# Attention scores on two row halves of TensorE, and one subtraction moved from VectorE to GpSimd

### Which function is being tuned?

```python
# x: (8, 256, 512), ctx: (8, 256, 512); 32 query heads, 8 key/value groups, head size 16
q = layernorm(x) @ Wq.T ; k = ctx @ Wk.T ; v = ctx @ Wv.T       # k, v: 8 groups x 16
score = einsum('bhqd,bhkd->bhqk', q, repeat(k, 4)) / sqrt(16)
o = einsum('bhqk,bhkd->bhqd', softmax(score), repeat(v, 4))
x = x + tanh(g_x) * (o @ Wfc.T + bfc)
h = layernorm(x)
x = x + tanh(g_f) * (mlp(h, shared 2048) + top2_weight(h) * mlp(h, routed 256))
```

### What was edited?

The two key groups of a chunk are put on contraction rows 0 to 49 and 64 to 113 (they shared rows 0 to 65, on separate columns), and the products of the two groups are issued in turn as pairs. The rows of zeros between the parts and the maximum are gone. The row maxima use three banks (two before), the maxima's transpose goes into the bank of the value products (it had its own), the split attention results have one buffer for each batch, and the order of the filling work is new. The low part of the split results is made by GpSimd in all blocks but the last. A query chunk is read by four DMAs (three before), in pieces of 1 KB.

```diff
-SM = P // 2 + 1
+SM = 3 * DH
 MROW = SM
 ST = MROW + 1
+ROWS = P // 2
...
-        STB, OTB, TPB, PJ = bank[2:4], bank[4], bank[5], bank[6:8]
+        STB, OTB, PJ = bank[2:4], bank[4], bank[6:8]
...
-        def sm_banks(n):
-
-            return 4 if isinstance(n, int) and n < 2 else 2
+        def sm_bank(n, s, u):
+
+            return bank[u % 4] if isinstance(n, int) and n < 2 else bank[(0, 1, 5)[(UNITS * s + u) % 3]]
...
-                for row, part in ((0, 0), (DH, 0), (2 * DH, 1)):
-                    src = q_scr[part, tb, c, :, bb * S:(bb + 1) * S].rearrange("(h d) q -> d h q", d=DH)
-                    sp.dma_start(r(q_st[row:row + DH, c, :, :]), src).then_inc(q_rd[c], 16)
+                for e in range(2):
+                    at, rows, tok = e * ROWS, slice(e * ROWS, (e + 1) * ROWS), slice(bb * S, (bb + 1) * S)
+                    sp.dma_start(r(q_st[at:at + 2 * DH, c, :, :]),
+                                 q_scr[tb, c, rows, :, tok].rearrange("(h d) a q -> (d a) h q", d=DH)).then_inc(q_rd[c], 16)
+                    sp.dma_start(r(q_st[at + 2 * DH:at + 3 * DH, c, :, :]),
+                                 q_scr[tb, c, rows, 0, tok].rearrange("(h d) q -> d h q", d=DH)).then_inc(q_rd[c], 16)
...
+            def a_low(n, c, bb):
+                pool.wait_ge(a_hi, n + 1)
+                g.tensor_tensor(a_split[False][bb][:, c, :], aT[:, c % 2, :], a_split[True][bb][:, c, :].bitcast(f32),
+                                ALU.subtract).then_inc(a_lo, 1)
...
+                    if not (first and s == 0):
+                        a_low(n - 1, (s - 1) % CHUNKS, (s - 1) % STEPS // CHUNKS)
...
-            def sm_unit(n, u, bb, c):
-
-                qt, g2, half = u // 2 % 2, u // 4, u % 2
-                banks = sm_banks(n)
-                if not (isinstance(n, int) and n == 0 and u < banks):
-                    pe.wait_ge(max_ok, UNITS * n + u + 1 - banks)
+            def sm_pair(n, s, v, bb, c):
+
+
+
+                qt, half = v // 2, v % 2
+                if isinstance(n, int) and n < 2:
+                    if UNITS * n + 2 * v >= 4:
+                        pe.wait_ge(max_ok, UNITS * n + 2 * v - 2)
+                else:
+                    pe.wait_ge(max_ok, UNITS * n + 2 * v - (0 if s == 0 and v == 0 else 1))
                 for j in range(2):
-                    h = g2 * RH + half * 2 + j
-                    last = mm(bank[u % banks][:, j * S:(j + 1) * S], q_st[0:SM, c, h, qt * P:(qt + 1) * P],
-                              k_st[0:SM, bb, 2 * c + g2, :], start=True, stop=True)
-                last.then_inc(sm_full, 1)
-
-            def st_unit(n, u, bb, c):
-
-                g2, kt, half = u // 4, u // 2 % 2, u % 2
-                if not (isinstance(n, int) and n == 0 and u < 2):
-                    pe.wait_ge(exp_ok, UNITS * n + u - 1)
-                h = g2 * RH + half * 2
-                mm(STB[u % 2][:, :], k_st[0:ST, bb, 2 * c + g2, kt * P:(kt + 1) * P], q_st[0:ST, c, h:h + 2, :],
-                   start=True, stop=True).then_inc(st_full, 1)
+                    for e in range(2):
+                        rows = slice(e * ROWS, e * ROWS + SM)
+                        last = mm(sm_bank(n, s, 2 * v + e)[:, j * S:(j + 1) * S],
+                                  q_st[rows, c, 2 * half + j, qt * P:(qt + 1) * P], k_st[rows, bb, c, :],
+                                  start=True, stop=True)
+                        if j == 1:
+                            last.then_inc(sm_full[e], 1)
+
+            def st_pair(n, v, bb, c):
+
+                kt, half = v // 2, v % 2
+                if isinstance(n, int) and n == 0 and v == 0:
+                    pe.wait_ge(max_ok, 2 * UNITS)
+                else:
+                    pe.wait_ge(exp_ok, UNITS * n + 2 * v)
+                for e in range(2):
+                    rows = slice(e * ROWS, e * ROWS + ST)
+                    mm(STB[e][:, :], k_st[rows, bb, c, kt * P:(kt + 1) * P], q_st[rows, c, 2 * half:2 * half + 2, :],
+                       start=True, stop=True).then_inc(st_full[e], 1)
...
             def mt_job(n, par):
+
                 pe.wait_ge(max_ok, UNITS * n + UNITS)
-                tr(TPB[0:16, 0:P], mcol[:, par, :]).then_inc(mt_tr, 1)
+                if not (isinstance(n, int) and n < 2):
+                    pe.wait_ge(ob_ok, n - 1)
+                tr(OTB[0:16, 0:P], mcol[:, par, :]).then_inc(mt_tr, 1)
...
-                    for u in range(UNITS):
+                    for v in range(UNITS // 2):
                         if look:
-                            if u == 0:
-                                pe.wait_ge(q_rd[ce], 48 * (2 * te + be + 1))
-                                pe.wait_ge(k_rd[be], 48 * (te + 1))
-                            sm_unit(n + 2, u, be, ce)
-                        if u == 0:
+                            if v == 0:
+                                pe.wait_ge(q_rd[ce], 64 * (2 * te + be + 1))
+                                pe.wait_ge(k_rd[be], 64 * (te + 1))
+                            sm_pair(n + 2, e % STEPS, v, be, ce)
+                        if v == 0:
                             pe.wait_ge(m_rd, 32 * (n + 1))
-                        st_unit(n, u, bb, c)
-                        if u == 1 and not (first and s == 0):
+                        st_pair(n, v, bb, c)
+                        if v == 0 and not (first and s == 0):
                             for p in (2, 3):
                                 pv_unit(n - 1, p, (s - 1) % STEPS // CHUNKS, (s - 1) % CHUNKS)
-                        if u == 5:
+                        if v == 2:
                             if c == 0:
                                 pe.wait_ge(vt_cp, 2 * t + bb + 1)
+                            if not last or s + 1 < STEPS:
+                                pe.wait_ge(mt_cp, n + 2)
                             for p in (0, 1):
                                 pv_unit(n, p, bb, c)
-                        if u == 2 and (not last or s + 1 < STEPS):
+                        if v == 1 and (not last or s + 1 < STEPS):
                             pe.wait_ge(mt_cp, n + 1)
-                            if last and 2 <= s <= 5:
-                                pe.wait_ge(x2_cp, 2 * (s - 1))
                             mt_job(n + 1, (s + 1) % 2)
```

More of the change, by code:

```diff
@@ L21 @@
 UNITS = 8
-CONSTS = 2
-SM = P // 2 + 1
+CONSTS = 1
+SM = 3 * DH
 MROW = SM
 ST = MROW + 1
+ROWS = P // 2
 VW = 32
@@ L287, in write_k, with read_q @@
                 sp.wait_ge(k_lo, tb + 1)
-                sp.dma_start(k_scr[0, tb, :, :], r(kx_h[:, :])).then_inc(k_wr, 16)
-                sp.dma_start(k_scr[1, tb, :, :], r(kx_l[:, :])).then_inc(k_wr, 16)
+                for part in range(2):
+                    sp.dma_start(k_scr[tb, :, part, :], r(kx_h[:, :])).then_inc(k_wr, 16)
+                sp.dma_start(kl_scr[tb, :, :], r(kx_l[:, :])).then_inc(kl_wr, 16)
+            def read_q(tb, bb, c, n, fresh):
+                if not fresh:
+                    scored(n)
+                sp.wait_ge(q_wr[c], 32 * (tb + 1))
+                for e in range(2):
[4 more added lines that the diff above has]
+                                 q_scr[tb, c, rows, 0, tok].rearrange("(h d) q -> d h q", d=DH)).then_inc(q_rd[c], 16)
@@ L291, in read_k @@
             def read_k(tb, bb):
+                tok = slice(bb * S, (bb + 1) * S)
                 sp.wait_ge(k_wr, 32 * (tb + 1))
-                for row, part in ((0, 0), (DH, 1), (2 * DH, 0)):
-                    src = k_scr[part, tb, :, bb * S:(bb + 1) * S].rearrange("(g d) s -> d g s", d=DH)
-                    sp.dma_start(r(k_st[row:row + DH, bb, :, :]), src).then_inc(k_rd[bb], 16)
+                for e in range(2):
+                    at = e * ROWS
+                    sp.dma_start(r(k_st[at:at + 2 * DH, bb, :, :]),
+                                 k_scr[tb, :, :, tok].rearrange("(c e d) a q -> e (d a) c q", e=2, d=DH)[e]).then_inc(k_rd[bb], 16)
@@ L338, in body @@
                     n = STEPS * t + s
-                    if s + 3 < STEPS or not last and s != 6:
+                    if s + 3 < STEPS or not last:
                         e = s + 3
@@ L342, in body @@
                         read_q(tb, e % STEPS // CHUNKS, e % CHUNKS, n, first and s == 0)
[L343 to L348, removed]
+                    if s in (0, 2) and not last:
+                        load_cx(t + 1, s)
+                        load_cx(t + 1, s + 1)
+                    if s == 4 and not last:
+                        write_k(t + 1)
                     if not last or s + 1 < STEPS:
@@ L541, in split_gu @@
             def split_gu(G, f):
-                if isinstance(G, int) and G < 2:
-                    pool.wait_ge(st_full, UNITS * (N - 2) if G == 0 else UNITS * N)
-                else:
+                if is_at(G, 1):
+                    pool.wait_ge(st_full[0], UNITS // 2 * N)
+                    pool.wait_ge(st_full[1], UNITS // 2 * N)
+                if not (isinstance(G, int) and G < 2):
```

(191 more changed lines are left out.)

338 lines of the change are left out of this document (118 added, 220 removed).

### What did one profiled run look like?

The page is one execution under the profiler, slowest core; times in us unless marked ns, Lnnn a source line. Parts: engine busy times, 40 slices in busy tenths (PEclk is TensorE's granted clock), DMA queues, the critical chain, the costliest instruction groups (busy, mean ns, idle before and its releaser), DMA issues.

```text
span 957.0 us, 14873 instructions
## 1 busy us (share of the span) xinstructions
PE 915.7 (96%) x4896; PEld 708.0 (74%) x4896; DVE 647.7 (68%) x1083; ACT 344.2 (36%) x637; POOL 487.1 (51%) x485
## 2 busy tenths in 40 slices
PE   4699999998999999999999999999999999999998
PEld 3566666776677666588888888887688888888887
DVE  6567878778877788576565665667766655666566
ACT  5156556546655477422112221135322111221111
POOL 4201301200130259878667966675588666786650
PEclk9758999899999799999999999999999999999999
DMA  7862435234443421212111211111321111111102
GB/s 274 166 170 59 95 101 89 71 86 95 78 109 77 88 37 19 74 60 67 45 55 55 66 44 44 56 54 44 110 67 49 63 44 46 64 48 61 44 1 88
DMA packets 42346, 70.83 MB, mean 74 GB/s; under 512 B 5312, under 2 KB 21184, under 8 KB 42048
## 3 DMA queue, kind: packets, MB, share of 16 engines
q1 hardware_dynamic: 42304, 70.29, 27.4%
HBM read 55.33 MB, written 14.68 MB: 73 GB/s over the span
## 4 chain that ended last, share of the span: by engine, by line
PE 73%; issue 17%; DVE 4%; DMA 2%; POOL 2%; ACT 2%; SPq 0%; POOLq 0%; DVEq 0%; ACTq 0%
PE bank L1241 21%; PE bank L1243 20%; PE bank L1242 20%; PE bank L1316 4%; PE bank L1296 3%; PE bank L1306 3%; PE bank L1246 1%; POOL xa L461 1%; DMA q_scr<-qx_l 1%; POOL cx_l L430 1%; PE bank L1565 1%; DMA wfc_raw<-wfc 1%; DVE x_l L1206 1%; DVE mcol L887 1%; DMA xa<-x 1%
## 5 line engine op out<-in xcount | busy, mean ns | idle before, releaser
L887 DVE TENSOR_REDUCE mcol<-bank 128x2 f32<-128x512 f32 x256 | 170.4, 679 | 59.2 <-PE bank L1296 58.4
L1241 PE MATMUL bank<-x_l,w_h 128*128 128x512 f32 x504 | 197.3, 391 | 2.8 <-DVE u L1077 2.6
L740 ACT ACTIVATE probs<-bank 128x512 f32<-128x512 f32 x256 | 150.7, 595 | 133.0 <-PE bank L1306 132.1
L1243 PE MATMUL bank<-x_h,w_h 128*128 128x512 f32 x504 | 196.2, 389 | 0.0
L1242 PE MATMUL bank<-x_h,w_l 128*128 128x512 f32 x504 | 196.2, 389 | 0.0
L595 ACT ACTIVATE hT_h<-bank 128x512 fp32r<-128x512 f32 x72 | 43.2, 600 | 360.4 <-DVE bank L1179 351.4
L551 POOL TENSOR_TENSOR w_l<-raw,w_h 128x512 fp32r<-128x512 f32 (+1 forms) x144 | 162.3, 1160 | 2.9
L1089 DVE SCALAR_TENSOR_TENSOR xa<-bank,tgf,xa 128x512 f32<-128x512 f32 x128 | 96.1, 751 | 77.7 <-PE bank L1243 77.6
L1296 PEld LDWEIGHTS bank<-k_st,q_st 65*128 65x128 f32 x512 | 97.2, 210 | 45.1 <-DVE mcol L887 16.8
L1296 PE MATMUL bank<-k_st,q_st 65*128 65x256 f32 x512 | 118.2, 321 | 12.0 <-DMA q_st<-q_scr 7.8
L430 POOL TENSOR_TENSOR cx_l<-cx_raw,cx_h 128x512 fp32r<-128x512 f32 x12 | 15.6, 1299 | 201.1 <-ACT cx_h L595 201.1
(11 more groups left out here) (148 smaller groups left out, 1377.5 us busy)
## 6 DMA issues: line engine op xcount, KB each, us to landing
raw<-w_gu SPq DMA_DIRECT2D x36, 512.0 KB, 3.3
q_st<-q_scr SPq DMA_DIRECT2D x96, 128.0 KB, 3.8
dnraw<-w_dn SPq DMA_DIRECT2D x36, 256.0 KB, 2.7
xa<-x SPq DMA_DIRECT2D x4, 1024.0 KB, 7.4
cx_raw<-ctxT SPq DMA_DIRECT2D x16, 256.0 KB, 3.5
q_scr<-qx_h SPq DMA_DIRECT2D x16, 256.0 KB, 2.1
q_scr<-qx_l SPq DMA_DIRECT2D x16, 256.0 KB, 2.3
out<-xa SPq DMA_DIRECT2D x16, 256.0 KB, 2.0
```

The lines of the kernel that those rows point to most:

```text
L740: nc.scalar.activation(probs[:, p, 2 * (u % 2):2 * (u % 2) + 2, :], STB[u % 2][:, :].rearrange("p (r q) -> p r q", r=2), ACT.Exp, scale=fl ...
L887: v.tensor_reduce(mcol[:, par, at:at + 2], bank[u % sm_banks(n)][:, :].rearrange("p (r k) -> p r k", r=2), AX.X, ALU.max).then_inc(max_ok, 1)
L1241: mm(out, a_h, b_l, start=start, stop=False, skip_group_check=onto)
L1243: return mm(out, a_h, b_h, start=False, stop=stop, skip_group_check=onto)
```

### How fast was the old version?

| what | before |
|---|---|
| time, median of 3 runs | 953.48 us (946.77 to 955.45) |
| time of the profiled execution | 958.83 us |
| span of its records | 957.0 us |
| mean granted TensorE clock | 0.968 |
| TensorE products busy | 915.7 us (96%) |
| VectorE busy | 647.7 us (68%) |
| ScalarE busy | 344.2 us (36%) |
| GpSimd busy | 487.1 us (51%) |

### What was predicted before the run?

TensorE was taken to bound the attention loop: 1.5 us saved by overlap less 0.3 us for new waits gives 1.2 us x 32 steps = 38 us, feed-forward unchanged; forecast 915 us, range 890 to 942.

### Did it help?

The edit saved 4.3% of the run time.

The changed kernel takes 910.64 us (median of 10 runs, 908.98 to 917.05) against 952.76 us (median of 10 runs, 946.77 to 955.45). The ratio is 0.9574, 95% interval 0.9549 to 0.9599: 42.1 us less.

A forecast was written before the change was run, and what follows sets the result against it.

The forecast's parts named there:

- the overlap: Attention loop, score and row-maximum products: pairs on two row halves run side by side, at most 1.9 us per step, taken as 1.5.
- TensorE bounds the loop: Attention loop: TensorE is the bound where the change acts, busy 10.3 us per step, with a new step of 9.1 us.
- VectorE, named as second: Attention loop: VectorE busy 8.4 us per step, 7.8 after losing a 0.55 us subtraction, not catching TensorE at once.
- the sixteen value products: Attention loop: 16 small tiles take 1.00 us instead of 1.92, read as real but not perfect overlap.
- New waits: Attention loop: score pairs wait for both earlier exponentials and the maxima's transpose shares the value bank; 0.3 us per step taken back.
- The other side: Row halves run one after the other, saving nil, new waits 0.3 us and more per step: about 965 us; slower given 0.06.
- the query reads: Query reads: they move the same bytes; no gain or loss given.

### Why was the prediction right?

The prediction was 915 us, range 890 to 942, with faster by over 1% at 0.85; 910.64 us was measured. The total is right, in part by luck: the overlap brought less than half of what the prediction took for it, and the rest of the rewritten loop and the clock, for which it had a loss or nothing, made up for it.

**The main cause.** The kernel gained 42.1 us. About half of it is the two row halves at work side by side: with all score products back over all rows, and everything else of the change kept, it took 931.66 us, so the halves are worth 21.0 us (18 to 19 us between executions granted the same clock). With both products of a pair on the same half it took 968.09 us, more than the kernel before. The other half, 20.7 us, came with the rest of the rewritten loop. There TensorE waited less and was granted more clock; which of the two brought how much is an estimate, since no run separates them.

**TensorE bounds the loop.** Right. VectorE, named as second at 8.4 us per step and 7.8 us without the subtraction, had room for that subtraction: with the subtraction put back on it the kernel took 911.62 us.

**The overlap, taken as 1.5 us per step of at most 1.9.** This is the mis-sized step. The overlap itself is complete: maximum products and scores of a pair take 0.66 us, of which 0.21 us is the change of array shape into and out of the halves; the remaining 0.45 us is about half of the 0.94 us they needed over all rows, 0.49 us saved per pair and 2.0 us per step. The Trainium skill ("TensorEngine Tiling (Array Packing)", Theoretical Speedup) gives up to 2x for contractions of 64 rows or fewer; the trace agrees, 0.45 us against 0.94. But every passage between products over all rows, over half the rows and over 32 columns costs about 0.10 us ahead of it and 0.11 us behind it. The next weights are not loaded early there: loads that start 0.23 us ahead of their product when the shape stays start together with it when the shape changes. The Trainium skill says on the same page (Tiling Modes, Key Properties) that a change of tiling mode drains the engine; it gives no price, the trace does, 0.10 and 0.11 us. A pair with projection products on both sides pays 0.42 us and keeps 0.07. A pair followed by the transposed maximum pays 0.31 us and keeps 0.18, since the projection product behind that transpose took 0.32 us before as well. A pair followed by value products, which had their own passage before, pays 0.21 us and keeps 0.28. With one, one and two of these per step the sum is an estimate of 0.81 us, and of 26 us in 32 steps; 21.0 us was measured. The difference is about what TensorE waited more: 11.1 us in the changed kernel, 5.5 us with score products over all rows. With only the scores on halves the kernel took 940.27 us, and with only the maxima on halves 948.52 us: neither gains on 931.66 us without any overlap.

The prediction had a piece of the price before it: the sixteen value products, in 1.00 us where single products would take 1.92, were taken as imperfect overlap in the array. Their four groups of four start at 244.87, 245.11, 245.33 and 245.54 us, and the projection product behind them at 245.87 us. So the last group takes 0.33 us where the one before it takes 0.21, and about 0.1 us of the 1.00 us is the passage. Full overlap at 0.12 us per group would be 0.48 us; why the groups start 0.21 to 0.24 us apart stays open.

**New waits, taken as 0.3 us lost per step.** Wrong in sign. TensorE's waits in and just around the loop went from 14.0 to 11.1 us, and were 5.5 us with score products over all rows: without the halves the rewritten loop waited 8.5 us less than the kernel before, and with them 5.6 us of that came back. The shared bank costs 2.5 us of waiting, but it frees a bank for the maxima: on two banks, with the transpose in its own, the kernel took 917.41 us and waited 18.4 us for maxima.

**What was not in the prediction.** The granted clock. In the loop of the profiled executions it was 0.94 before and 0.98 after, and 1.00 with products over all rows. If a lower clock stretches the loop by its shortfall, that is 338.3 us x 0.06 = 20.3 us against 293.8 us x 0.02 = 5.9 us. The 44.5 us by which the profiled loop became shorter then divide into about 20 us for the halves, 10 us for the other changes in the loop (8.5 us of waits fewer, comparing the kernel before with the run over all rows), and 14 us for the clock. This split is of the two profiled executions, and the clock's part is an estimate; no run changed the clock alone. Over all executions the clock counts for less: those granted 0.981 to 0.985 have a median span of 945.0 us before and 911.5 us after (five of each), so 33.5 of the 42.1 us are there without a difference in the clock.

**The other side.** The strongest objection was that the halves run one after the other, with the time at about 965 us. With both products of a pair forced onto one half the kernel took 968.09 us: the price was near, the condition did not hold.

**GpSimd and the query reads.** The first brings nothing, as 911.62 us against 910.64 shows. The reads moved the same bytes and were not tried by themselves; TensorE waited for one of them once, 1.4 us, in the loop of the changed kernel.

### What carries over to other kernels?

Two products of small contraction on separate row halves of TensorE do run side by side, but each passage to another array shape costs about 0.2 us here, nearly as much as one pair of 512-column products saves. So put all products of one shape next to each other, and next to others that change the shape anyway; where only one kind of score product was split into halves, the split earned nothing. Price a reshaped product from its neighbours' starts, not from its own duration.

### What was not expected of the hardware?

- The cost of a change of shape, about 0.10 us ahead and 0.11 us behind, is not recorded as a wait: the products look busy (0.50 us instead of 0.39), and only the distance between starts and the weight loads show it.
- Two products in a row on the same row half gain nothing over products over all rows: from start to start one maximum product took 0.119 us on one half and 0.120 us over rows 0 to 64 (medians). That four of them took 0.59 us and not 0.48 is the 0.11 us of the first product after a change of shape.
- The granted clock differs between kernels in stretches where TensorE hardly waits, and between executions of one kernel (0.976 to 0.991 in four with all score products over all rows). In the run with both products on one half it was 0.50, the level of 1.2 GHz, from 60 to 90 us with TensorE busy throughout (windows: us, busy time of each engine, clock, DMA share, GB/s):

```profile
core 0: us, PE busy (x) PEld busy (x) DVE busy (x) ACT busy (x) POOL busy (x), PEclk, DMA share, GB/s
60.00:70.00 10.00, 10.00 (x46) 6.13 (x43) 5.61 (x10) 5.06 (x10) 1.27 (x1) 0.50 0.56 182
70.00:80.00 10.00, 10.00 (x49) 5.84 (x51) 5.25 (x10) 5.91 (x13) 1.95 (x2) 0.50 0.02 6
80.00:90.00 10.00, 10.00 (x48) 5.26 (x41) 5.02 (x10) 3.09 (x8) 0.73 (x1) 0.50 0.31 93
```

  In the kernel after it was 1.00 from 60 to 70 us, with TensorE busy 7.99 us, and fell to a mean of 0.83 from 310 to 320 us, behind 10 us with TensorE busy 7.98 us:

```profile
core 0: us, PE busy (x) PEld busy (x) DVE busy (x) ACT busy (x) POOL busy (x), PEclk, DMA share, GB/s
300.00:310.00 10.00, 7.98 (x87) 4.29 (x87) 9.96 (x17) 9.01 (x19) 9.53 (x12) 1.00 0.15 43
310.00:320.00 10.00, 9.45 (x77) 5.23 (x75) 8.21 (x16) 7.19 (x15) 9.63 (x11) 0.83 0.15 40
```

  What makes it fall or rise earlier in one kernel than in another stays open; runs whose scores are not the wanted ones work on other values too, and whether that bears on the clock was not tried.
